# Experts of two layers on assignments sorted by expert, and one set of scatters placed in earlier stages

### Which function is being tuned?

```python
def _L0_ffn_ref(features, ...):                      # features = layernorm(x), E = 6, D = H = 256, TOP_K = 2
    rh = relu(features @ router_w1 + router_b1)
    expert_logits = softmax(rh @ router_w2 + router_b2)
    top_w, top_i = top_k(expert_logits, TOP_K)
    routing_weights = softmax(top_w)
    h1 = relu(einsum('bsd,edh->bseh', features, expert_w1) + expert_b1)
    h2 = relu(einsum('bseh,ehf->bsef', h1, expert_w2) + expert_b2)
    expert_out = einsum('bsef,efo->bseo', h2, expert_w3) + expert_b3
    sel = take_along_axis(expert_out, top_i[:, :, :, None], axis=2)
    return sum(sel * routing_weights[..., None], axis=2)

def _L2_ffn_ref(tokens, ...):                        # E = 8, TOP_K = 2
    probs = softmax(tokens @ router_w.T)
    rw, re = top_k(probs, TOP_K)
    rw = rw / maximum(rw.sum(-1, keepdims=True), 1e-12)
    combine = zeros((N, E)).at[arange(N)[:, None], re].set(rw)
    out = tokens
    for e in range(E):
        h = gelu(tokens @ w1[e] + b1[e])
        out = out + combine[:, e:e + 1] * (h @ w2[e] + b2[e])
    return out
```

### Which lines change?

1. `dispatch` (in place of `top_two` and a transpose of the weights) counts the assignments of each expert, gives each of the 6400 assignments a place in a list that is sorted by expert and padded to tiles of 128, and turns that list into `source` (the token of each place), `dest` (where its result row goes) and `owner` (the expert of each tile): 55 tiles for six experts, 57 for eight.
2. `route` also writes the normalised tokens to DRAM as rows.
3. `routed` (in place of `experts`) gathers 128 token rows for each tile, transposes them, runs them through the owner's matrices, and scatters the result rows to DRAM.
4. `Blend` reads both result rows of every token and adds them to x with their weights.
5. The second order's scatters are taken out of the expert stage: four follow each batch of the first layer's edge pass, and five (was three) and nine (was six) stand beside the steps of its attention.

```diff
 def edge_pass(kit, name, kind, order, row_table, key_rows, heads, width, acc, guest=None, after_batch=None):
...
                         pool.indirect_dma_start(
                             rows[:, n % RING, k, 0:RW], None, row_table,
                             bass.IndirectOffsetOnAxis(index[:, t:t + 1].bitcast(U32), 0)).then_inc(gathered[n % RING], 16)
+                    if after_batch:
+                        after_batch(pool)
...
-def top_two(kit, name, logits, experts, comb, probs_weight, blank):
...
+def dispatch(kit, name, logits, experts, probs_weight, share, source, dest, owner):
...
+            @block.tensor
+            def _(pe):
+                pe.wait_ge(chosen, 1)
+                flat = both[:].rearrange("p t e -> p (t e)")
+                nc.tensor.matmul(ps_in[:, 0:NT * E_], kit.later[:], flat, start=True, stop=True)
+                nc.tensor.matmul(ps_all[:, 0:NT * E_], kit.ones[:], flat, start=True, stop=True).then_inc(counted, 1)
+                pe.wait_ge(marked_row, 1)
+                pe.wait_ge(marked_tile, 1)
+                for k in range(KT):
+                    pe.wait_ge(low, k + 1)
+                    ins = nc.tensor.matmul(ps_map[:, 0:2 * HI], hot_lo[:, k, :], marks[:, k].rearrange("p j h -> p (j h)"),
+                                           start=k == 0, stop=k == KT - 1)
...
+            @block.vector
...
+                v.tensor_tensor(hot_hi[:], bcast(hi_f[:], HI, 2), bcast(kit.iota[:, 0:HI], KT, 1),
+                                ALU.is_equal).then_inc(high, 1)
...
+                for k in range(KT):
+                    v.tensor_scalar(hot_lo[:, k, :], iota_b[:], lo_f[:, k:k + 1], None, ALU.is_equal).then_inc(low, 1)
...
+def routed(kit, name, tokens, result, weights, biases, last_bias, source, dest, owner, func, beside=None):
+    MT = owner.shape[1]
+    hid = len(weights) - 1
+    RING, OUT = 8, 4
+    LAG = 2 * hid + 1
+    BANKS = 2 if hid == 1 else 1
...
+                if n not in held:
+                    held[n] = nc.values_load_multi_w_load_instructions(
+                        owner[:, n * 8:min(n * 8 + 8, MT)], engines=[only], min_val=0, max_val=EX - 1,
...
+            @block.gpsimd
+            def _(pool):
+                for i in range(MT + RING):
+                    if i < MT:
+                        if i >= RING:
+                            pool.wait_ge(turned, i - RING + 1)
+                        pool.indirect_dma_start(got[:, i % RING, :], None, tokens, bass.IndirectOffsetOnAxis(
+                            source[:, i:i + 1], 0)).then_inc(arrived[i % RING], 16)
+                    j = i - RING
+                    if j >= 0:
+                        pool.wait_ge(rowed, j + 1)
+                        pool.indirect_dma_start(result, bass.IndirectOffsetOnAxis(dest[:, j:j + 1], 0),
+                                                rows[:, j % OUT, :], None).then_inc(scattered[j % OUT], 16)
...
+                def layer(j, l):
...
+                    src = hidden[l - 1] if l else got_t
+                    for f in range(2):
+                        ins = nc.tensor.matmul(ps_h[l][:, j % BANKS, 0:D], src[:, j % 2, f, :],
+                                               weights[l][:, ds(of(j), 1), f, :].squeeze(1), start=f == 0, stop=f == 1,
+                                               skip_group_check=True)
+                    ins.then_inc(made[l], 1)
+
+                def turn_hidden(j, l):
+                    pe.wait_ge(kept[l], j + 1)
...
+                    for f in range(2):
+                        ins = nc.tensor.transpose(ps_ht[l][:, j % BANKS, f * P:(f + 1) * P], drawn[l][:, j % 2, f * P:(f + 1) * P],
+                                                  kit.ident[:])
...
+                for i in range(MT + LAG):
+                    if present(i):
+                        turn(i)
+                    for l in range(hid):
+                        if present(i - 1 - 2 * l):
+                            layer(i - 1 - 2 * l, l)
+                        if present(i - 2 - 2 * l):
+                            turn_hidden(i - 2 - 2 * l, l)
+                    if present(i - LAG):
+                        out(i - LAG)
...
+class Blend:
...
+    def sync(self, sp, i):
+        if i == -2:
+            for c in range(NC):
+                t, n = begun(c)[0], len(begun(c))
+                for k in range(2):
+                    sp.dma_start(self.got[:, k, t:t + n, :], self.table[k * NP + t * P:k * NP + (t + n) * P, :]
+                                 .rearrange("(t p) w -> p t w", p=P)).then_inc(self.arrived[c], 16)
...
-        edge_pass(kit, "L0_edges", "dual", order, scratch["L0"], None, 4, 64, acc)
+        edge_pass(kit, "L0_edges", "dual", order, scratch["L0"], None, 4, 64, acc, after_batch=lambda pool: later.some(pool, 4))
...
-                         loads=mix_in, besides=(lambda pool: later.some(pool, 3), lambda pool: later.some(pool, 6)))
+                         loads=mix_in, besides=(lambda pool: later.some(pool, 5), lambda pool: later.some(pool, 9)))
...
-        experts(kit, "L0_experts", xn, x, [e1, e2, e3], [eb1, eb2], eb3, comb_t, scratch["shares"], ACT.Relu, beside=lambda pool: later.some(pool, 6))
+        routed(kit, "L0_experts", scratch["tokens"], scratch["spread"], [e1, e2, e3], [eb1, eb2],
+               eb3.rearrange("p (e d) -> p e d", e=6), *plan[1:], ACT.Relu)
+        blend = Blend(plan[0], scratch["spread"])
+        flow(kit, "L0_blend", [blend, TurnIn(None, x, 1, blend)])
...
-    rows = Rows([[(src, w, n)]], finish, units[-1].last + 1, units[-1])
+    rows = Rows([[(src, w, n), (xn, None, D)]], finish, units[-1].last + 1, units[-1], sink=sink,
+                setup=lambda s: {"row": s.sb("row", [P, 2, D])})
     flow(kit, f"{name}_norm2", units + [rows], loads=loads, loads_later=loads_later)
-    top_two(kit, f"{name}_top", logits, n, comb, probs_weight, comb_t)
-    turn_rows(kit, f"{name}_comb_turn", comb, comb_t[0:8, :])
+    dispatch(kit, f"{name}_plan", logits, n, probs_weight, *plan)
...
-        experts(kit, "L2_experts", xn, x, [e1, e2], [eb1], eb2, comb_t, scratch["shares"], ACT.Gelu)
+        routed(kit, "L2_experts", scratch["tokens"], scratch["spread"], [e1, e2], [eb1],
+               eb2.rearrange("p (e d) -> p e d", e=8), *plan[1:], ACT.Gelu)
+        blend = Blend(plan[0], scratch["spread"])
+        flow(kit, "L2_blend", [blend, TurnIn(None, x, 1, blend)])
```

More of the change, by code:

```diff
@@ L1147, in vector, with edge_pass @@
         yield from norm(1)
-def edge_pass(kit, name, kind, order, row_table, key_rows, heads, width, acc, guest=None):
+def edge_pass(kit, name, kind, order, row_table, key_rows, heads, width, acc, guest=None, after_batch=None):
     nc = kit.nc
@@ new lines, in routed, with owners, of, present @@
+def routed(kit, name, tokens, result, weights, biases, last_bias, source, dest, owner, func, beside=None):
+    nc = kit.nc
+    MT = owner.shape[1]
+    EX = weights[0].shape[1]
+    hid = len(weights) - 1
+    RING, OUT = 8, 4
+    LAG = 2 * hid + 1
+    BANKS = 2 if hid == 1 else 1
+    with Stage(kit, name) as s:
+        got = s.sb("got", [P, RING, D])
+        got_t = s.sb("got_t", [P, 2, 2, P])
+        drawn = [s.sb(f"drawn{l}", [P, 2, D]) for l in range(hid)]
+        hidden = [s.sb(f"hidden{l}", [P, 2, 2, P]) for l in range(hid)]
+        rows = s.sb("rows", [P, OUT, D])
+        ps_t = s.ps("ps_t", [P, BANKS, 512])
+        ps_h = [s.ps(f"ps_h{l}", [P, BANKS, 512]) for l in range(hid)]
+        ps_ht = [s.ps(f"ps_ht{l}", [P, BANKS, 512]) for l in range(hid)]
+        ps_o = s.ps("ps_o", [P, BANKS, 512])
+        arrived = [s.sem(f"arrived{b}") for b in range(RING)]
+        scattered = [s.sem(f"scattered{b}") for b in range(OUT)]
+        made, kept, bent, raised = ([s.sem(f"{n}{l}") for l in range(hid)] for n in ("made", "kept", "bent", "raised"))
+        turned, copied, result_made, rowed = (s.sem(n) for n in ("turned", "copied", "result_made", "rowed"))
+        def owners(only):
+            held = {}
+            def of(j):
+                n = j // 8
+                if n not in held:
+                    held[n] = nc.values_load_multi_w_load_instructions(
+                        owner[:, n * 8:min(n * 8 + 8, MT)], engines=[only], min_val=0, max_val=EX - 1,
+                        skip_runtime_bounds_check_because="a count of 1 to EX experts begun, less one")[1]
+                    held.pop(n - 2, None)
+                return held[n][j % 8]
+            return of
+        def present(j):
+            return 0 <= j < MT
+        with nc.Block() as block:
+            @block.gpsimd
[11 more added lines that the diff above has]
+                                                rows[:, j % OUT, :], None).then_inc(scattered[j % OUT], 16)
+                    if beside:
+                        beside(pool)
+                for b in range(OUT):
+                    pool.wait_ge(scattered[b], 16 * len(range(b, MT, OUT)))
+            @block.tensor
+            def _(pe):
```

(155 more changed lines are left out.)

132 lines of the change are left out of this document (added).

### What does the profiler show before the change?

The page is one execution under the profiler, slowest core; times in us unless marked ns, Lnnn a source line. Parts: engine busy times, 40 slices in busy tenths (PEclk is TensorE's granted clock), DMA queues, the critical chain, the costliest instruction groups (busy, mean ns, idle before and its releaser), DMA issues. The chain is left out here.

```text
span 7624.5 us, 84609 instructions
## 1 busy us (share of the span) xinstructions
PE 5477.4 (72%) x21806; PEld 3599.0 (47%) x21806; DVE 3788.4 (50%) x9408; ACT 2917.8 (38%) x8107; POOL 3185.7 (42%) x3157
## 2 busy tenths in 40 slices
PE   3434355667897788877885668899768876888767
PEld 2222233344554566654453444555555553555544
DVE  6676355552211699985344323412356674545601
ACT  4454177761222244420113333122256664555211
POOL 3747455535464366630016651200066624555111
PEclk9999766678898877778987779699856666787588
DMA  3424211110100455530013321110133333333223
GB/s 105 131 82 131 74 38 39 42 29 3 52 21 25 135 159 158 159 97 13 9 55 88 91 78 28 41 40 26 36 101 106 106 78 96 88 90 92 57 95 89
DMA packets 270909, 568.93 MB, mean 75 GB/s; under 512 B 86158, under 2 KB 137282, under 8 KB 264386
## 3 DMA queue, kind: packets, MB, share of 16 engines
q0 software_dynamic: 134496, 314.63, 16.4%
q1 hardware_dynamic: 136034, 249.90, 10.0%
HBM read 519.28 MB, written 45.00 MB: 74 GB/s over the span
## 5 line engine op out<-in xcount | busy, mean ns | idle before, releaser
L1296 POOL DMA_INDIRECT L_edges_rows<-scratch_L_kv,L_edges_index x416 | 481.9, 1158 | 353.3 <-PE L_edges_ps_sum L1572 236.3
L1296 POOL DMA_INDIRECT L3b_edges_rows<-scratch_L3b,L3b_edges_index x416 | 396.4, 953 | 506.5 <-PE L3b_edges_ps_sum L1572 300.2
L1296 POOL DMA_INDIRECT L3a_edges_rows<-scratch_L3a,L3a_edges_index x416 | 442.8, 1064 | 386.4 <-DMA L3a_edges_last<-order_dst_last 154.1
L504 POOL DMA_INDIRECT scratch_by_dst<-dst_record,dst_dest x400 | 447.0, 1117 | 339.3 <-issue 107.7
L1296 POOL DMA_INDIRECT L_edges_rows<-scratch_L,L_edges_index x416 | 410.0, 986 | 327.4 <-DVE L_edges_msg L1343 187.3
L523 POOL DMA_INDIRECT scratch_by_src<-src_record,src_dest x400 | 385.4, 964 | 329.9 <-issue 113.5
L681 POOL DMA_INDIRECT L_edges_rows<-scratch_L,L_edges_index x416 | 393.6, 946 | 308.4 <-PE L_edges_ps_sum L693 110.1
L3119 ACT ACTIVATE L_experts_hidden<-L_experts_ps_h,L_eb_sb 128x400 f32<-128x400 f32 x320 | 187.7, 593 | 619.5 <-PE L_experts_ps_h L3081 453.7
L3129 DVE TENSOR_TENSOR L_experts_gated_h<-L_experts_hidden,L_experts_share_rows 128x800 f32<-128x800 f32 x112 | 111.0, 992 | 620.1 <-ACT L_experts_hidden L3119 609.4
L1437 DVE TENSOR_TENSOR L_acc<-L_edges_ps_sum,L_acc 128x264 f32 (+1 forms) x832 | 359.8, 432 | 117.5 <-DVE L_acc L1437 58.0
L693 PE MATMUL L_edges_ps_sum<-L_edges_rows,L_edges_hot 128*128 128x256 f32 x832 | 269.0, 464 | 193.3 <-issue 92.2
(11 more groups left out here) (768 smaller groups left out, 12797.7 us busy)
## 6 DMA issues: line engine op xcount, KB each, us to landing
x<-scratch_dst_key_rows SPq DMA_DIRECT2D x50, 512.0 KB
x<-scratch_src_key_rows SPq DMA_DIRECT2D x50, 512.0 KB
L_experts_w<-in_L_w SPq DMA_DIRECT2D x16, 1024.0 KB
L_edges_rows<-scratch_L,L_edges_index POOLq DMA_INDIRECT x832
L_edges_lo_rows<-order_src_lo_rows SPq DMA_DIRECT2D x52, 256.0 KB
L3a_edges_lo_rows<-order_dst_lo_rows SPq DMA_DIRECT2D x52, 256.0 KB
L3b_edges_lo_rows<-order_dst_lo_rows SPq DMA_DIRECT2D x52, 256.0 KB
x<-scratch_dst_lo_rows SPq DMA_DIRECT2D x50, 256.0 KB
```

What stands on the lines that cost most here:

```text
L504: pool.indirect_dma_start(order["table"], bass.IndirectOffsetOnAxis(order["dest"][:, t:t + 1], 0), order["record"][:, t, :], None).then_in ...
L1296: pool.indirect_dma_start(rows[:, n % RING, k, 0:RW], None, row_table, bass.IndirectOffsetOnAxis(index[:, t:t + 1].bitcast(U32), 0)).then_ ...
```

### What were the times without the change?

| | |
|---|---|
| time, median of 3 runs | 6938.1 us (6935.31 to 6941.87) |
| span of the profiled execution | 7624.5 us |
| PE busy | 5477.4 us (72% of the span) |
| DVE busy | 3788.4 us (50%) |
| ACT busy | 2917.8 us (38%) |
| POOL busy | 3185.7 us (42%) |
| DMA | 568.93 MB, mean 75 GB/s |

### Did it help?

The kernel now needs 0.76% more time.

| | before | after |
|---|---|---|
| time, median of 4 runs each | 6939.98 us | 6993.81 us |
| span of the profiled execution | 7624.5 us | 6987.0 us |

The ratio is 1.0076, with a 95% interval from 1.0059 to 1.0094: 54 us slower, where 190 us faster were forecast. The execution whose profile stands ahead of the prediction was 10% longer than every timed run of the same kernel, so the stages before are read here from a new profile of the same kernel (span 6933.0 us, the first experiment).

The account below looks back on a forecast made before the run. The prediction took TensorE alone to bound the two expert stages: 806 us become about 533, minus 273; moved scatters on GpSimd add about 40 us in the edge pass and 40 beside attention, net about minus 190: 6745 us, range 6650 to 6850.

Parts of the forecast that it names:

- the room on GpSimd in the edge pass: First layer's edge pass: 208 moved scatters make a batch 15.0 us against 14.2 over 52 batches, about 40 us more.
- The warning that was seen and set aside: Whole profile: its span is 10% over the timed runs; left unscaled, since the expert stages are plain matmul time.
- the term that asked for free time on an engine: First layer's edge pass: GpSimd takes 208 more scatters for about 40 us, as batches already took 14.2 us.
- The attention: First layer's attention: the other 192 scatters take 240 us beside its 212 us; with waits about 40 us more.
- The experts: First and third layers' expert stages: sorted into at most 55 and 57 tiles, 440 and 366 us become 218 and 155.
- the way to lose that the prediction named: Expert stages: short, dependent matmuls leave TensorE at half clock, stages keep 407 and 285 us, total near 7060; slower 0.05.
- the blends: Added after each of the two layers' experts: reading 6.5 MB back costs some 60 us, judged by the kernel's last stage.
- The plans and token rows: Added in each of the two layers: longer plan chain on DVE and token rows, about 20 us beyond what they replace.
- 273: Expert stages with blends and plans added: 806 us become about 533, a saving of 273 us before GpSimd's scatters.

Follow-up runs that it names:

- the first experiment: The kernel before, unchanged, profiled anew because the earlier profile spanned 7624.5 us; measured 6935.21 us in a single run.

### Why the forecast of a gain was wrong

The main cause of the 54 us: the change moves 277 scatter issues of GpSimd out of the first layer's expert stage, where TensorE, busy for 401 of 407 us, set the end and they were hidden, into an edge pass and an attention in which GpSimd itself sets the end. The move alone, with the experts as before, made the kernel 342 us slower (7288.11 us). Sorting the experts on top of it took 294 us off (6993.81 us); by its own stages it is worth about 320. By stages, the kernel before in the new profile against the kernel after, in us:

| stage | before | after | difference |
|---|---|---|---|
| first layer, edge pass | 566.4 | 834.5 | +268.1 |
| first layer, attention | 119.9 + 79.8 | 180.1 + 106.0 | +86.4 |
| first layer, norm, routing, plan | 76.2 | 95.1 | +18.9 |
| first layer, experts | 407.4 | 202.6 | -204.8 |
| first layer, blend | | 27.2 | +27.2 |
| third layer, norm, routing, plan | 114.9 | 132.4 | +17.5 |
| third layer, experts | 363.9 | 157.1 | -206.8 |
| third layer, blend | | 27.4 | +27.4 |
| sum | | | +33.9 |

The other 20 us are not pinned down: they are spread over stages that the change does not touch, for instance the fourth layer's second edge pass, 757.9 us before and 767.0 after. That one varies between runs, whatever the change: from its first gather to its last it is 702.6 us before, 712.7 after, and 699.3 in the changed kernel whose first edge pass has no scatters. The first edge pass itself is 13 us longer in the whole change than with the scatters moved alone (834.5 against 821.4 us); why is not shown.

**The step that failed: the room on GpSimd in the edge pass.** The prediction said that twelve issues would make a batch 15.0 us, against the 14.2 us that the profile before showed, so about 40 us more. The 15.0 was nearly right: about 15.5 us a batch were measured. The 14.2 was not the pace of the timed runs. It came from one execution that spanned 7624.5 us where the timed ones take 6940; in that execution GpSimd waited 187.3 us for VectorE in this very pass, and the waits were taken for room, though eight issues at the prediction's own 1.25 us come to 10.0. In a new profile of the same kernel, with a span of 6933.0 us, the pace is 10.2 us, and after the first load GpSimd waits for nothing there but its own issuing: eight issues and nothing else. From 566.4 to 834.5 us, 208 scatters cost 1.29 us each, a whole issue, and that is the slope of a stage paced by GpSimd. With the scatters taken out of the pass and 203 of them issued in a stage of their own, the pass fell to 566.2 us and the kernel took the same time (6997.55 us); with four memsets of 1.2 us after each batch in their place, and no DMA, the pass took 810.8 us. The Trainium skill, in "DMA: Bandwidth & Descriptors", section "SWDGE vs HWDGE vs iDMA", says that for a DMA issued from GpSimd, direct or indirect, a core of GpSimd computes the descriptors in software. By that rule a scatter takes up the engine like any of its instructions, and the traces agree: on average 0.97 to 1.0 us busy and 0.30 us of issue for each scatter, in the pass as in a stage with nothing beside it.

**The warning that was seen and set aside.** The prediction noted that the profile's span was 10% over the timed runs, and let the expert stages stand unscaled. That cost little for the experts, 407.4 and 363.9 us against the 440 and 366 that were used. But the extra time did not lie evenly: the edge pass alone had 218 us of it (784 against 566), and the term that asked for free time on an engine rested on just that stage. The old page had a sign of it: ahead of the instructions of this line ScalarE idled there for 70.6 us on "issue", waiting for nothing that the profile shows, and all of it in this pass. In the new profile it does not.

```profile
L1635 ACT ACTIVATE L_edges_hot<-iota,L_edges_lo 128x128 f32<-128x128 f32 x832 | 265.0, 388 | 126.0 <-issue 70.6
```

Why that execution was slower, no run shows.

**The attention: right in kind, short in size.** The 192 scatters were to take 240 us beside an attention of 212 us, with waits 40 us more. Measured, the attention went from 199.7 to 286.1 us, so 86 us more. The 240 us of issuing were about right, 192 at 1.27 us. But in the first stage, which begins at 1616.9 us, GpSimd waits 18.6 us for TensorE before its first scatter (start, duration, in brackets the idle time since the stages before):

```profile
1635.53 0.96 POOL L523 DMA_INDIRECT scratch_by_src<-src_record,src_dest  x1 [54.36 <-PE L_mix_context_u_ps L2444]
```

Its 125 scatters then take 159 us, and with the stage's end that makes the 180.1 us. The second stage has a like lead-in, 15 us. So again the base was too long (212 us for 199.7), and the lead-in of each stage was missing.

**The experts: the mechanism right, the gain larger than said, and not for the reason given.** For the two expert stages 218 and 155 us were forecast and 202.6 and 157.1 measured, so they save 412 us where 433 were said, as the first had not taken 440 us before. They run at a granted clock of 0.95 and 0.96, the higher of the two levels nearly throughout; so the way to lose that the prediction named, short matmuls at half clock, did not come. What made up for it is the blends: one was put at 60 us and took 27: it reads 6.5 MB at 241 GB/s, twice the rate of the last stage of the kernel, by which it was sized (111 GB/s, with a gather from GpSimd in it). The plans and token rows took 18 us a layer where 20 were said. Together the sorting gives, by its stages, about 320 us instead of 273; that this is near is in part two misses that offset each other. In the third layer alone, where no scatter moves, it made the kernel faster: 6779.91 us, ratio 0.9772 (0.9753 to 0.9791).

### What carries over to other kernels?

Before a profile is used for how much room an engine has in a stage, set its span beside the timed runs; where it is longer, idle time of the engines is the first thing not to trust, and a sum of the bare issue times (here 8 gathers × 52 batches × 1.27 us, busy and issue, or 528 us for the pass) gives the pace that a stage may really have. Busy time alone would not: in this pass ScalarE is busy for 518.3 of 566.4 us and GpSimd, which sets the pace, for 403.8, as the 0.30 us between its issues do not count. Work that is hidden under one engine's stage is free only as long as that stage lasts: a change that shortens the stage can evict what was hidden there (277 issues at 1.27 us are, by estimate, 352 us, against the 202.6 us that the sorted experts last; leaving them there was not run), and the place to send it is one in which its own engine does not set the end. And a bundle of changes is worth splitting: here one part of this one, alone, was 2.3% faster.

### What did the runs show of the hardware?

Issued in a row, an indirect DMA of 128 rows holds GpSimd for about 1.25 to 1.3 us (mostly 0.95 to 0.97 us busy, 0.30 us to the next), for a gather of 544 bytes a row as for a scatter of 16; with nothing beside them, 203 scatters took a stage of 270.0 us, 1.33 us each with its start and end. The Trainium skill's "GPSIMD Engine Reference", section "Key points", names GpSimd as the only place to issue indirect DMAs; no run here tried another.

Plain reads of rows of 1 KB from DRAM ran at 241 GB/s in the blends, with the 16 DMA engines busy 75% of the time.
